# A four-stage graph network on one core: row extremes taken of negated, scaled scores, two results kept in PSUM, all low halves of attention rows on VectorE

## The chip, the cores and the metric

One core of a Trainium2 chip runs the whole program. The metric is device microseconds of one launch. The kernel before was timed three times: 1991.42, 1996.66 and 1997.31 us, median 1996.66 us.

## What is computed

Sixteen graphs of 512 nodes with 256 features go through four residual layers, each behind a layer norm and a ReLU: a hypergraph convolution pair (`F` below), a masked attention with 8 heads of 64 whose weights get the adjacency and exp(-adjacency) added (`A`), a pairwise-tanh attention normalised by its row sum and multiplied by the degree, and a mean aggregation with a ReLU (both in `B`). Cut to the lines the change touches:

```python
dots = einsum('bhid,bhjd->bhij', q, k) * scale          # layer 2
dots = where(mask, dots, -big)
attn = softmax(dots, axis=-1) * 0.33
...
A = exp(A) * A_shape                                    # layer 3
A = A / sum(A, axis=-1) * sum(A_shape, axis=-1)         # row sum, then degree
out = A @ x @ w
...
agg = einsum('bij,bjf->bif', adj, x) / maximum(deg, EPS)  # layer 4
out = relu(x @ W_left.T + agg @ W_right.T);  x = x + out
```

## The kernel before

Each graph passes three stages, F, A and B, and the program is a software pipeline: in a "part" F runs on one graph, A on the graph before and B on the one before that. There are 18 parts. Part 0 has F alone, part 1 F and A, parts 2 to 15 all three, part 16 A and B, part 17 B alone. No engine is synchronised at a part's end; semaphores say what waits for what.

Every engine works off a list of tasks in program order, and a task is a few instructions. The table `ORDER` (L109) fixes the merge of several streams per engine by letters: V, Q, S, M, E, H, L, W, T, P, N and O are streams of stage A (value tiles, later query/key tiles, scores, maxima, exponentials, high halves, low halves, odd low halves, turns, products with V, head scalings, output rows), I is the scale-and-negate of the maxima, F is stage F, J, K, B are streams of stage B. There is one string per engine for parts with F and A, one for F, A and B, one for A and B.

Attention works in 16 pair tiles per graph (`score` k, L1298): TensorE makes the scores of two heads for 128 rows into two of three PSUM banks `psS`. VectorE (`max_`, L996) adds the mask, writes the rows to SBUF and keeps their maxima; `bias` (L1010) turns the two maxima into -scale*max; ScalarE (`exp`, L727) makes exp(scale*row+bias) with the row sum; ScalarE (`high`, L741) rounds the pair to 16 bits; the rest, row minus high half, is subtracted by VectorE for even k (`low`, L1017) and by GpSimd for odd k (`low`, L550). SyncE's queue turns both halves by DMA (`turn`, L449), and TensorE multiplies them with V (`pv`, L1313). `rows` and `pieces` have three slots each.

All other products share four PSUM banks in turn: `claim` (L1169) makes TensorE wait until the product four uses earlier has been read, by the semaphores in `freed` (L350). The task names that the steps below use: `ht`, `dn`, `m`, `u`, `w1`, `gt`, `z`, `m2`, `x1`, `h1t`, `qk` of stage F, in that order, each waiting for the evacuation of the one before by ScalarE (high half) and VectorE (low half); `at`, `gz`, `wo`, `h2t`, `y`, `sb`, `o2`, `h3t`, `zp`, `agg` of stage B. Layer norms are statistics on VectorE, four small instructions on GpSimd (`ln_scales`, L510) and the application on ScalarE (`h0`, `ln1_apply`, `h1`, `h2`, `h3`). GpSimd's other work is the subtraction and two sums of `h0` (L532), `gexp` (L544), `pair_exp` (L569) and `olow` (L557).

`o2` on VectorE (L1077) takes a reciprocal of the row sum out of the bank into `rden`, multiplies it by `deg` (both in SBUF), and uses it to scale the product. `agg` (L1087) scales the last product and adds, into `hb` in SBUF; `result` (L1092) applies the ReLU and adds `xb`, from and to SBUF.

Of the kernel before, what the change touches and what calls it, by code (L numbers as in the profile page):

```python
# [57 lines left out]
def tiles(name, count, behind=None):  # L58

    tasks = []  # L60
    for t in range(count):
# [68 lines left out]
    "AB": {  # L130
        "sp": ("JJJJTXTTTTTTTTTTTTTTTOOBXOO"),
        "pool": ("GWKKKFWKWBWWBBWBBBWWOOFOOFFF"),
        "act": ("VFVFEEFQHEVEQFHJFVEFJFQEHEEJHQEEHEEFQJHEFEHEZFFEFQFHFFBZEEFBBFHEEBBFBFEBFFHFBEBBZHEE"
                "HFFBFFZEBEHEGEEHEHBBBEEBHBBBFOFOOFOFFFF"),
        "dve": ("MFMIVFMVMFIMMQLVQFMIMIMVMFFKQIFBLKMMMMBBIIQLQMKFMBBILKBMBFBFFFBMNIFMMFMIMQFBFIBBFLFB"
                "FFBBFMFMFFFFBFFFIBNBMLBFMFMIFFMFFFBMMBBILBFFBFBIBBBNMMLBIBFBNFBFBBBBBBFF"),
        "pe": ("VFFSVSQSVQFJFSFJVQSBKJPSFFKQSBJQPBSKPKBFSFFFFFPFFFZFFFQFZFPSSBFPBBBBFBPFBSFSZPFFBSBZ"
                "PFSPBFBPSFPBPBBBBFBFFPPFBPBFBB"),
# [51 lines left out]
def gnn_kernel(nc, x, adj, nodemask, W1, b1, gamma, beta, W2, b2, Wqkv, Wout, bout, w, a, W3, out):  # L190
    with ExitStack() as ctx:
# [63 lines left out]
        smax = sb("smax", [P, ROW_SLOTS, 2])  # L255
        nbias = sb("nbias", [P, ROW_SLOTS, 2])
# [76 lines left out]
        nbias_done = sem("nbias_done")  # L333
        exp_done = sem("exp_done")
        high_done = sem("high_done")
        low_done = [sem(f"low_done{i}") for i in range(2)]
# [18 lines left out]
                 "agg": (by_dve, 4)}  # L355
# [140 lines left out]
        def _(pool):  # L496
# [53 lines left out]
            def low(b, k):  # L550

                n = b.nth(PAIR_TILES, k)
                pool.wait_ge(high_done, b.nth(PAIR_TILES, k + 1))
                pool.tensor_tensor(pieces[:, n % PIECE_SLOTS, 1], rows[:, n % ROW_SLOTS],  # L554
                                   pieces[:, n % PIECE_SLOTS, 0], ALU.subtract).then_inc(low_done[1], 1)

# [275 lines left out]
        def _(dve):  # L832
# [163 lines left out]
            def max_(b, g):  # L996
# [4 lines left out]
                if e == 0 and b.nth(PAIR_TILES, k) >= ROW_SLOTS:  # L1001
                    freed_by = b.nth(PAIR_TILES, k) - ROW_SLOTS
                    dve.wait_ge(low_done[freed_by % 2], freed_by // 2 + 1)
# [426 lines left out]
```

## Time and profile before

| what | value |
|---|---|
| median of 3 runs | 1996.66 us |
| profiled execution, its own time | 1991.16 us |
| its span, first to last instruction | 1989.4 us |
| TensorE busy | 1852.2 us, 93% |
| ScalarE busy | 1557.5 us, 78% |
| VectorE busy | 1476.1 us, 74% |
| GpSimd busy | 808.8 us, 41% |

The profiled execution is 5.5 us under the median of the runs. The page gives busy time per engine, the span in 40 slices, the chain of work that ended last, the costliest groups by line and the DMA issues. Beside the page the trace was asked for stretches (busy time of each engine in a window), for waits (who waited for whom), for groups by line and shape, and for the timeline of an engine in a window. The parts 2 to 15 repeat every 114.75 us; one of them, from 887.5 to 1002.25 us, is read throughout, and its neighbours where a step lies across its end.

### The profile page before, as it was taken

The numbers are of one execution on the slowest core, as the hardware profiler recorded it, in microseconds if no ns is written. First come the engines' busy times: TensorE is split into PE (matmuls) and PEld (weight loads), VectorE is DVE, ScalarE is ACT, GpSimd is POOL, SyncE is SP. The second block draws the span as 40 slices with busy tenths as digits, with TensorE's granted clock in tenths as the row PEclk, the third lists the DMA queues.
The fourth block names the chain that finished last, engine by engine and source line by source line (L and its number), as shares of the span: only waits on it lengthen the run. The fifth ranks groups of instructions, "written<-read, shape, count | busy, mean of one in ns | idle before, by whom it ended". The sixth has DMA issues, their size and how long they took to land.

```text
span 1989.4 us, 46615 instructions
## 1 busy us (share of the span) xinstructions
PE 1852.2 (93%) x16542; PEld 1269.4 (64%) x16542; DVE 1476.1 (74%) x3708; ACT 1557.5 (78%) x3065; POOL 808.8 (41%) x733
## 2 busy tenths in 40 slices
PE   4588999999999999999999999999999999999766
PEld 3346676666766666666766666676666667676554
DVE  4486887868687786868788786878878687887622
ACT  3487897979798797979889797978979797897722
POOL 2132534535343443534353353545345354434321
PEclk9899999999999999999999999999999999999888
DMA  5146656575475656556565655546565565656520
GB/s 126 33 70 112 137 93 134 92 126 107 90 139 94 140 91 140 86 103 129 86 145 92 140 88 123 105 84 142 97 140 91 124 104 83 143 99 116 103 64 11
DMA packets 671988, 210.07 MB, mean 106 GB/s; under 512 B 634640, under 2 KB 654736, under 8 KB 671760
## 3 DMA queue, kind: packets, MB, share of 16 engines
q1 hardware_dynamic: 671760, 207.09, 54.6%
q8 instruction: 135, 2.21, 0.5%
q14 instruction: 93, 0.76, 0.1%
HBM read 47.62 MB, written 8.39 MB: 28 GB/s over the span
## 4 chain that ended last, share of the span: by engine, by line
PE 64%; ACT 13%; DVE 12%; issue 7%; SPq 1%; POOL 1%; DMA 1%; ACTq 0%; DVEq 0%; POOLq 0%
PE bank L1181 18%; PE psS L1309 6%; PE bank L1336 6%; PE bank L1243 5%; PE psO L1327 5%; PE bank L1389 5%; ACT rows L737 4%; PE bank L1345 4%; PE bank L1261 3%; DVE pieces L1021 2%; DVE rden L1082 2%; PE bank L1271 2%; PE bank L1353 2%; PE bank L1208 2%; DVE xb L1084 1%
## 5 line engine op out<-in xcount | busy, mean ns | idle before, releaser
L554 POOL TENSOR_TENSOR pieces<-rows,pieces 128x1024 f16<-128x1024 f32 x128 | 273.6, 2137 | 407.8 <-ACT pieces L750 407.8
L737 ACT ACTIVATE rows<-rows,nbias,escale 128x512 f32<-128x512 f32 x512 | 411.4, 806 | 8.9 <-DVE nbias L1014 8.8
L1007 DVE CUSTOM_DVE_ANT_0 rows<-psS,mbias 128x512 f32<-128x512 f32 x512 | 342.0, 685 | 54.2 <-PE psS L1309 26.7
L750 ACT ACTIVATE pieces<-rows 128x1024 f16<-128x1024 f32 x256 | 267.9, 1053 | 2.5
L1327 PEld LDWEIGHTS psO<-vs,pt 128*128 128x128 f16 x6144 | 205.4, 98 | 40.9 <-issue 14.1
L1327 PE MATMUL psO<-vs,pt 128*128 128x64 f16 x6144 | 214.4, 193 | 3.0 <-DMA pt<-pieces 2.6
L1309 PE MATMUL psS<-qk 64*128 64x512 f16 x1536 | 210.4, 379 | 6.7 <-DVE smax L1007 5.9
L1181 PE MATMUL bank<-cols,wqks 128*128 128x512 f16 x768 | 185.1, 385 | 3.7 <-DVE cols L992 2.8
L548 POOL TENSOR_TENSOR th<-th,adjb 128x512 f32<-128x512 f32 x64 | 91.0, 1431 | 217.6 <-ACT th L767 217.6
L1021 DVE TENSOR_TENSOR pieces<-rows,pieces 128x1024 f16<-128x1024 f32 x128 | 157.4, 1229 | 16.6 <-ACT pieces L750 16.6
L572 POOL TENSOR_TENSOR th<-th,adjb 128x512 f32<-128x512 f32 x64 | 87.3, 1366 | 120.3 <-ACT th L801 120.3
L1181 PEld LDWEIGHTS bank<-cols,wqks 128*128 128x128 f16 x768 | 71.9, 99 | 95.1 <-issue 19.1
L1374 PE MATMUL bank<-yz,th 128*128 128x257 f32 x512 | 122.2, 392 | 7.4 <-POOL th L572 7.4
L560 POOL TENSOR_TENSOR opiece<-orow,opiece 128x512 f16<-128x512 f32 x64 | 76.4, 1204 | 115.0 <-ACT opiece L759 115.0
L1389 PE MATMUL bank<-yz,adjb 128*128 128x256 f32 x512 | 119.6, 382 | 0.9 <-ACT hb L819 0.9
L1336 PE MATMUL bank<-zs,th 128*128 128x256 f32 x512 | 119.7, 381 | 0.0
L1309 PEld LDWEIGHTS psS<-qk 64*128 64x128 f16 x1536 | 55.1, 94 | 100.6 <-issue 66.9
L1243 PE MATMUL bank<-w2t,rbuf 128*128 128x256 f32 x512 | 118.2, 385 | 1.0 <-ACT rbuf L681 1.0
L977 DVE SCALAR_TENSOR_TENSOR qk<-bank,wback,qk 128x512 f16<-128x512 f32 x128 | 95.8, 748 | 25.7 <-ACT qk L710 24.1
L1374 PEld LDWEIGHTS bank<-yz,th 128*128 128x128 f32 x512 | 96.4, 193 | 27.8 <-POOL th L572 8.1
L710 ACT ACTIVATE qk<-bank,wback 128x512 f16<-128x512 f32 x128 | 86.8, 678 | 26.7 <-PE bank L1181 26.7
L1243 PEld LDWEIGHTS bank<-w2t,rbuf 128*128 128x128 f32 x512 | 94.9, 190 | 18.9 <-issue 5.9
(183 smaller groups left out, 4139.9 us busy)
## 6 DMA issues: line engine op xcount, KB each, us to landing
rbuf<-in_adj_dram SPq DMA_DIRECT2D x16, 1024.0 KB, 6.3
adjb<-in_adj_dram SPq DMA_DIRECT2D x64, 256.0 KB, 3.5
xs<-in_x_dram SPq DMA_DIRECT2D x16, 512.0 KB, 4.8
pt<-pieces SPq DMA_TRANSPOSE x512, 3.2
out_dram<-hb SPq DMA_DIRECT2D x16, 512.0 KB, 3.2
mrow<-in_nodemask_dram SPq DMA_DIRECT2D x16, 64.0 KB, 7.2
th<-in_L_gnn_W_dram SPq DMA_DIRECT2D x2, 512.0 KB, 9.1
adjb<-in_L_gnn_W_qkv_dram SPq DMA_DIRECT2D x4, 256.0 KB, 5.2
```

Of the source, the lines that this page charges most:

```text
L554: pool.tensor_tensor(pieces[:, n % PIECE_SLOTS, 1], rows[:, n % ROW_SLOTS], pieces[:, n % PIECE_SLOTS, 0], ALU.subtract).then_inc(low_done ...
L737: act.activation(rows[:, slot, e, :], rows[:, slot, e, :], ACT.Exp, bias=nbias[:, slot, e:e + 1], scale=escale[:, b.slot, t:t + 1], accum_ ...
L750: act.activation(pieces[:, n % PIECE_SLOTS, 0], rows[:, n % ROW_SLOTS], ACT.Copy).then_inc(high_done, 1)
L1007: dve.tensor_tensor_reduce(rows[:, slot, e, :], psS[b.nth(2 * PAIR_TILES, g) % 3][:], mbias[:, b.slot], 1.0, -3.4e38, ALU.add, ALU.max, sm ...
L1021: dve.tensor_tensor(pieces[:, n % PIECE_SLOTS, 1], rows[:, n % ROW_SLOTS], pieces[:, n % PIECE_SLOTS, 0], ALU.subtract).then_inc(low_done[ ...
L1181: last = pe.matmul(out_, stationary(i, f), moving(j, f), start=(n == 0), stop=(n == len(steps) - 1))
L1243: last = pe.matmul(out_[:, 0:D], rbuf[:, t, h * P:(h + 1) * P], w2t[:, h, :], start=(h == 0), stop=(h == HD - 1))
L1309: last = pe.matmul(psS[(first + e) % 3][:], qk16[half, 0, i, p, t * P:(t + 1) * P], qk16[half, 1, j, p, :], start=(n == 0), stop=(n == len ...
L1327: last = pe.matmul(to, pt[:, n % TURNED_SLOTS, i, e, j, :], vs[:, j, 2 * p + e, c, :], start=(m == 0), stop=(m == len(steps) - 1))
L1336: last = pe.matmul(out_[:, 0:D], th[:, t, j * P:(j + 1) * P], zs[:, j, :], start=(j == 0), stop=(j == NT - 1))
L1374: last = pe.matmul(out_[:, 0:D + 1], th[:, t, j * P:(j + 1) * P], yz[:, j, 0:D + 1], start=(j == 0), stop=(j == NT - 1))
L1389: last = pe.matmul(out_[:, 0:D], adjb[:, t, j * P:(j + 1) * P], yz[:, j, 0:D], start=(j == 0), stop=(j == NT - 1))
```

## The change

The maxima: `max_` now multiplies the sum of score and mask by a per-row factor of -scale (the tile `escale` holds that instead of +scale) and keeps the minimum, so that `exp` can take the minimum as its bias and -1 as its scale. `bias` and its semaphore go, on VectorE 16 tasks per graph. `low` is a VectorE task for all 16 pair tiles and GpSimd has none. `o2` writes the reciprocal into a free column of the bank and multiplies it from there by `deg`. `agg` writes its sum back into its bank and `result` reads it there; the bank is free only after `result`. `ORDER` is new for every engine, and the parts with F and A, with all three and with A and B now take the same strings, with the tasks of the missing stage left out.

```diff
 STREAMS = {
-    "I": ("A", tiles("bias", PAIR_TILES)),
...
-    "L": ("A", [("low", k) for k in range(0, PAIR_TILES, 2)]),
-    "W": ("A", [("low_odd", k) for k in range(1, PAIR_TILES, 2)]),
+    "L": ("A", tiles("low", PAIR_TILES)),
...
     "FAB": {
-        "sp": ("JJJJXTXTTTTTTTTTTTTTTTOOBOO"),
-        "pool": ("KWKKKGFWFBWWBBWBBFWBWWFOOFOO"),
-        "act": ("VVVEEQHEEVQJHQJJEEHEEJFEFGEFHHFFEQEZHQFEEQHFFFBZZZFBBEEHFEEBBBBHBFBEEBHEFBFFBEHEEFHF"
-                "FFEEHEEHFFBFFBEFEBHFFEFEBHBBBFOFOFOFFO"),
-        "dve": ("VMMVIMMIVQMMLVIQMMQMKIBMKFIKLFBFBMBMBKBFBLIMBMQBFIMQMFQFFFFFFNLIMMFIBMBMFBMBBBIMLIMF"
-                "BBBMBFFFFFIFFFMNMBLBBBBIBMMIBBBMLMFFMMFIFIBNFBFFLFFFFFFFFFFNBFBBFBBBBBFF"),
-        "pe": ("VVSVSQSVQJSQJBSJKKJKSFFBPFFBKBFQPSZQQSFPPFSFFZZZFBBSFPSBBBBBSFPPSFFFPBBBPSBFPFFFSPFF"
-               "FSFBPFBFPFFBBFFFFBBPPBPFBBFBFF"),
+        "sp": ("JJJXJTXTTTTTTTTTTTTTTTOOBOO"),
+        "pool": ("KKKGKFBFBBBBFBFOOFOO"),
+        "act": ("VVEEVVHQEJEJQHEQEEJEHGJFFFHEFEHQZEEFZQHEEQEFHFFFBZZFBBEHFEBBEBBEHBEHFBBFEEBFHFBEEFHF"
+                "FFFEEHEFEFHBFEFBBEHEFFEFFHBBBBFOFFOFOFO"),
+        "dve": ("VMVMMMVVMMLQMMQLQMFKBFKMKBLBBBFKMBBMBQLBMFLMMQMNFQFFFFFFFLMLFBBMMMFLBBBBMMLFFBBBBFFF"
+                "MFFLFFMNBMLBBBBBMMBLBBMMFMLLMFFFNBBMFFFFLLFFFFFFFFFNBBBFBBFBBBFF"),
+        "pe": ("VVSVSVSQJQJSQBSJKSKJFKBFBFKFBQZPZFSQSQPPPFFFFSZZFBBSFPBBBBSBFFPFPSFPBSBBBPSFFFPFPSFF"
+               "SFFPBBFFFFPBBFFFFBBPPBPFBBFBFF"),
     },
...
-                 "agg": (by_dve, 4)}
+                 "agg": ({"agg": sum_done}, 4)}
...
-                act.activation(escale[:, b.slot], mcol8[:], ACT.Copy, scale=DIM_HEAD ** -0.5).then_inc(mask_done, 1)
+                act.activation(escale[:, b.slot], mcol8[:], ACT.Copy, scale=-DIM_HEAD ** -0.5).then_inc(mask_done, 1)
...
-                act.wait_ge(nbias_done, b.nth(PAIR_TILES, k + 1))
+                act.wait_ge(by_dve["max"], b.nth(2 * PAIR_TILES, g + 1))
...
-                act.activation(rows[:, slot, e, :], rows[:, slot, e, :], ACT.Exp, bias=nbias[:, slot, e:e + 1],
-                               scale=escale[:, b.slot, t:t + 1],
+                act.activation(rows[:, slot, e, :], rows[:, slot, e, :], ACT.Exp, bias=lowest[:, slot, e:e + 1],
+                               scale=-1.0,
                                accum_out=esum[:, p % 2, t, e:e + 1]).then_inc(exp_done, 1)
...
-                dve.tensor_tensor_reduce(rows[:, slot, e, :], psS[b.nth(2 * PAIR_TILES, g) % 3][:], mbias[:, b.slot], 1.0, -3.4e38,
-                                         ALU.add, ALU.max, smax[:, slot, e:e + 1]).then_inc(by_dve["max"], 1)
+                dve.tensor_tensor_reduce(rows[:, slot, e, :], psS[b.nth(2 * PAIR_TILES, g) % 3][:], mbias[:, b.slot],
+                                         escale[:, b.slot, k % NT:k % NT + 1], 3.4e38,
+                                         ALU.add, ALU.min, lowest[:, slot, e:e + 1]).then_inc(by_dve["max"], 1)
...
-                dve.reciprocal(rden[:, s], bank_of(b, "o2", t)[:, D:D + 1]).then_inc(rden_done, 1)
+                dve.reciprocal(bank_of(b, "o2", t)[:, D + 1:D + 2], bank_of(b, "o2", t)[:, D:D + 1]).then_inc(rden_done, 1)
...
-                dve.tensor_tensor(rden[:, s], rden[:, s], deg[:, b.index % 3, s], ALU.mult).then_inc(rden_done, 1)
+                dve.tensor_tensor(rden[:, s], bank_of(b, "o2", t)[:, D + 1:D + 2], deg[:, b.index % 3, s], ALU.mult)\
+                    .then_inc(rden_done, 1)
...
-                dve.scalar_tensor_tensor(hb[:, t, :], bank_of(b, "agg", t)[:, 0:D], rdeg[:, b.index % 3, t:t + 1],
+                dve.scalar_tensor_tensor(bank_of(b, "agg", t)[:, 0:D], bank_of(b, "agg", t)[:, 0:D], rdeg[:, b.index % 3, t:t + 1],
                                          hb[:, t, :], ALU.mult, ALU.add).then_inc(by_dve["agg"], 1)
...
-                dve.scalar_tensor_tensor(hb[:, t, :], hb[:, t, :], 0.0, xb[:, t, :], ALU.max, ALU.add)\
+                dve.scalar_tensor_tensor(hb[:, t, :], bank_of(b, "agg", t)[:, 0:D], 0.0, xb[:, t, :], ALU.max, ALU.add)\
                     .then_inc(sum_done, 1)
```

## Rows read from the trace of the kernel before

**Rows 1.** Stretch of one steady part: length, busy time per engine, TensorE clock, DMA.
```profile
887.50:1002.25 114.75, 113.14 (x1031) 77.90 (x1030) 90.58 (x230) 96.13 (x190) 50.24 (x45) 1.00 0.58 112
```
**Rows 2.** Waits of TensorE, whole span: line, released by, total us, times, longest.
```profile
PE bank L1236 <- DVE xb L1084: 21.7, 14, 1.6
```
**Rows 3.** Timeline, 961 to 966 us: start, us, engine, line, tiles, [idle before].
```profile
961.34 0.16 DVE L1082 TENSOR_TENSOR rden<-rden,deg 128x1 f32<-128x1 f32 x1
...
962.58 1.91 DVE L1082 TENSOR_TENSOR rden<-rden,deg 128x1 f32<-128x1 f32 x1
...
962.32 2.16 POOL L554 TENSOR_TENSOR pieces<-rows,pieces 128x1024 f16<-128x1024 f32 x1 [4.37 <-ACT pieces L750]
...
965.15 0.63 PE L1236 MATMUL bank<-ident,rbuf 128*128 128x128 f32 x4 [1.55 <-DVE xb L1084]
```
**Rows 4.** Groups by line and shape, one part: count, busy us, mean ns, idle before.
```profile
L554 POOL TENSOR_TENSOR pieces<-rows,pieces 128x1024 f16<-128x1024 f32 x8 | 17.1, 2136 | 24.0 <-ACT pieces L750 24.0
...
L1021 DVE TENSOR_TENSOR pieces<-rows,pieces 128x1024 f16<-128x1024 f32 x8 | 9.7, 1218 | 1.1 <-ACT pieces L750 1.1
...
L1007 DVE CUSTOM_DVE_ANT_0 rows<-psS,mbias 128x512 f32<-128x512 f32 x32 | 21.4, 684 | 2.8 <-PE psS L1309 1.4 <-POOL pieces L554 1.3
...
L1014 DVE TENSOR_SCALAR nbias<-smax,escale 128x2 f32<-128x2 f32 x16 | 4.6, 289 | 0.1
...
L1094 DVE SCALAR_TENSOR_TENSOR hb<-hb,xb 128x256 f32<-128x256 f32 x4 | 3.4, 864 | 0.0
...
L1082 DVE TENSOR_TENSOR rden<-rden,deg 128x1 f32<-128x1 f32 x4 | 2.4, 596 | 0.1
```
**Rows 5.** Timeline, 909 to 912 us, VectorE and GpSimd.
```profile
909.77 1.22 DVE L1021 TENSOR_TENSOR pieces<-rows,pieces 128x1024 f16<-128x1024 f32 x1
...
910.13 1.99 POOL L548 TENSOR_TENSOR th<-th,adjb 128x512 f32<-128x512 f32 x1 [3.91 <-ACT th L767]
```
**Rows 6.** Timeline, 897 to 903 us, ScalarE, VectorE and TensorE.
```profile
897.32 0.80 ACT L737 ACTIVATE rows<-rows,nbias,escale 128x512 f32<-128x512 f32 x1
...
898.68 0.67 ACT L710 ACTIVATE qk<-bank,wback 128x512 f16<-128x512 f32 x1
899.25 0.58 ACT L766 ACTIVATE adjb<-bank 128x512 f32<-128x512 f32 x1
...
899.61 0.74 DVE L977 SCALAR_TENSOR_TENSOR qk<-bank,wback,qk 128x512 f16<-128x512 f32 x1
...
902.30 0.82 PE L1309 MATMUL psS<-qk 64*128 64x512 f16 x6
```
**Rows 7.** Timeline, 917 to 925 us, ScalarE, GpSimd and TensorE.
```profile
917.64 0.60 ACT L637 ACTIVATE hrow<-xs,nmr,rstd 128x256 f32<-128x256 f32 x1 [0.87 <-POOL nmr L523]
...
921.76 2.07 POOL L536 TENSOR_TENSOR hz<-hrow,hz 128x1024 f16<-128x1024 f32 x1 [2.07 <-ACT hz L637]
...
918.98 0.86 PE L1327 MATMUL psO<-vs,pt 128*128 128x64 f16 x24
...
920.53 0.83 PE L1181 MATMUL bank<-wvo,cols 128*128 128x256 f16 x6
...
924.63 0.28 PE L1208 MATMUL bank<-hz,hmat 128*128 128x258 f16 x1
```
**Rows 8.** Timeline, 931 to 935 us, VectorE and TensorE.
```profile
931.69 0.48 DVE L936 SCALAR_TENSOR_TENSOR mm<-bank,binv,mm 128x256 f16<-128x256 f32 x1 [0.16 <-ACT mm L645]
...
932.55 1.89 PE L1219 MATMUL bank<-htm,mm 128*128 128x512 f16 x8
```
**Rows 9.** Timeline, 953 to 962 us, VectorE, ScalarE and TensorE.
```profile
953.34 1.16 DVE L1014 TENSOR_SCALAR nbias<-smax,escale 128x2 f32<-128x2 f32 x1
...
958.38 2.91 ACT L675 ACTIVATE rbuf<-rbuf,nmr,rstd 128x512 f32<-128x512 f32 x4
...
961.34 0.66 PE L1236 MATMUL bank<-ident,rbuf 128*128 128x128 f32 x4
```
**Rows 10.** Stretch of part 1, columns as in the first group.
```profile
104.50:199.00 94.50, 80.64 (x809) 49.00 (x808) 71.03 (x174) 76.05 (x149) 31.28 (x26) 0.96 0.57 96
```

More of the change, by code:

```diff
@@ new lines @@
+        "pool": ("KKKGKFBFBBBBFBFOOFOO"),
+        "act": ("VVEEVVHQEJEJQHEQEEJEHGJFFFHEFEHQZEEFZQHEEQEFHFFFBZZFBBEHFEBBEBBEHBEHFBBFEEBFHFBEEFHF"
+                "FFFEEHEFEFHBFEFBBEHEFFEFFHBBBBFOFFOFOFO"),
+        "dve": ("VMVMMMVVMMLQMMQLQMFKBFKMKBLBBBFKMBBMBQLBMFLMMQMNFQFFFFFFFLMLFBBMMMFLBBBBMMLFFBBBBFFF"
+                "MFFLFFMNBMLBBBBBMMBLBBMMFMLLMFFFNBBMFFFFLLFFFFFFFFFNBBBFBBFBBBFF"),
+        "pe": ("VVSVSVSQJQJSQBSJKSKJFKBFBFKFBQZPZFSQSQPPPFFFFSZZFBBSFPBBBBSBFFPFPSFPBSBBBPSFFFPFPSFF"
+                "SFFPBBFFFFPBBFFFFBBPPBPFBBFBFF"),
@@ L129 @@
     },
     "AB": {
[L131 to L138, printed above, removed]
+        "sp": ("JJJXJTXTTTTTTTTTTTTTTTOOBOO"),
@@ new lines @@
+        "pool": ("KKKGKFBFBBBBFBFOOFOO"),
+        "act": ("VVEEVVHQEJEJQHEQEEJEHGJFFFHEFEHQZEEFZQHEEQEFHFFFBZZFBBEHFEBBEBBEHBEHFBBFEEBFHFBEEFHF"
+                "FFFEEHEFEFHBFEFBBEHEFFEFFHBBBBFOFFOFOFO"),
+        "dve": ("VMVMMMVVMMLQMMQLQMFKBFKMKBLBBBFKMBBMBQLBMFLMMQMNFQFFFFFFFLMLFBBMMMFLBBBBMMLFFBBBBFFF"
+                "MFFLFFMNBMLBBBBBMMBLBBMMFMLLMFFFNBBMFFFFLLFFFFFFFFFNBBBFBBFBBBFF"),
+        "pe": ("VVSVSVSQJQJSQBSJKSKJFKBFBFKFBQZPZFSQSQPPPFFFFSZZFBBSFPBBBBSBFFPFPSFPBSBBBPSFFFPFPSFF"
+                "SFFPBBFFFFPBBFFFFBBPPBPFBBFBFF"),
@@ L254, in gnn_kernel @@
         rows = sb("rows", [P, ROW_SLOTS, 2, NODES])
-        smax = sb("smax", [P, ROW_SLOTS, 2])
-        nbias = sb("nbias", [P, ROW_SLOTS, 2])
+        lowest = sb("lowest", [P, ROW_SLOTS, 2])
         pieces = sb("pieces", [P, PIECE_SLOTS, 2, 2, NODES], F16)
@@ L332, in gnn_kernel @@
         shared_done = sem("shared_done")
-        nbias_done = sem("nbias_done")
         exp_done = sem("exp_done")
         high_done = sem("high_done")
-        low_done = [sem(f"low_done{i}") for i in range(2)]
+        low_done = sem("low_done")
         einv_done = sem("einv_done")
@@ L458, in turn @@
                     if part == 1:
-                        sp.wait_ge(low_done[n % 2], n // 2 + 1)
+                        sp.wait_ge(low_done, n + 1)
                         sp.sem_inc(sp_went, 1)
@@ L548, in gexp @@
                 pool.tensor_tensor(tile, tile, adjb[:, t, :], ALU.add).then_inc(shared_done, 1)
[L550 to L555, printed above, removed]
             def olow(b, t):
@@ L572, in pair_exp @@
                 pool.tensor_tensor(th[:, t, :], th[:, t, :], adjb[:, t, :], ALU.mult).then_inc(pair_done, 1)
-            walk("pool", {("F", "ln0"): ln_scales("ln0", 0), ("F", "mask"): mask, ("F", "h0"): h0, ("B", "gexp"): gexp, ("A", "orow"): olow, ("A", "low_odd"): low,
+            walk("pool", {("F", "ln0"): ln_scales("ln0", 0), ("F", "mask"): mask, ("F", "h0"): h0, ("B", "gexp"): gexp, ("A", "orow"): olow,
                              ("F", "ln1"): ln_scales("ln1", 0), ("F", "ln2"): ln_scales("ln2", 0),
@@ L1001, in max_ @@
                 if e == 0 and b.nth(PAIR_TILES, k) >= ROW_SLOTS:
[L1002 to L1003 removed]
+                    dve.wait_ge(low_done, b.nth(PAIR_TILES, k) - ROW_SLOTS + 1)
                 if k == 0:
@@ L1124, in _ @@
                 ("F", "w1"): w1, ("F", "z"): z, ("F", "m2"): m2, ("F", "x1"): x1, ("F", "qk"): qk, ("A", "qk"): qk,
-                ("A", "v"): v, ("A", "max"): max_, ("A", "bias"): bias, ("A", "low"): low,
+                ("A", "v"): v, ("A", "max"): max_, ("A", "low"): low,
                 ("A", "heads"): heads, ("B", "gz"): gz_, ("B", "wo"): wo_, ("F", "deg"): deg_, ("B", "y"): y,
```

18 lines of the change are left out of this document (2 added, 16 removed).

## The prediction

> **What bounds the kernel now.** I read the page first, then stretches, then waits, then timelines around the one wait that is left. The stretch of one steady part shows TensorE busy for 113.14 of 114.75 us at a granted clock of 1.00 (its upper level, 2.4 GHz), with ScalarE at 96, VectorE at 91 and GpSimd at 50 us [rows 1]. So a steady part can lose at most what TensorE waits in it, and no other engine can be the bound by its sum. The waits of TensorE show what that is: 21.7 us in 14 waits, one in each of the 14 parts that hold all three stages, and always the same, a `gt` transpose (L1236) that claims a PSUM bank which `o2` on VectorE (L1084) has not released [rows 2]. The timeline says why. The multiply of `o2` by `deg` (L1082), 128x1 numbers, takes 0.16 us where nothing is in its way. The last one of the part takes 1.91 us: it starts at 962.58, GpSimd's low half (L554) runs from 962.32 to 964.48, and the multiply ends at 964.49. TensorE then starts 1.55 us late [rows 3]. VectorE waited for the GpSimd instruction to end, both reading SBUF.
>
> The rule of the Trainium skill for this is in "SBUF — State Buffer", section "Who interferes with whom": a VectorE instruction with two SBUF inputs and a GpSimd instruction that reads SBUF can't run together, and the second to start waits for all of the first. The row agrees (1.91 us, ending 0.01 us after GpSimd).
>
> **Part by part: instructions.** Per steady part, on VectorE: eight more low halves by 1.218 us are +9.7 us. Sixteen `bias` by 0.289 are -4.6 us. Four multiplies that read a bank instead of `rden` fall from 0.596 to the free 0.16, -1.7 us. Four `result` by 0.864 should fall to about the 0.48 of an instruction of 256 elements with one bank operand, -1.5 us [rows 3, 4, 8]. Net +1.9, so 92.5 of 113 us: it stays covered by TensorE, with 20 us to spare; without that cover it would be 1.9 us a part. GpSimd loses eight by 2.136, -17.1 us [rows 4], which is worth nothing by itself, since it had 64 us free, but nothing of it can stand in the way of the last multiply any more. The multiply is also safe in a second way: one of its operands now comes from PSUM.
>
> On the same point the Trainium skill speaks against the change: "Perfetto Trace Analysis", section "Optimizing Scalar/DVE Operations", gives a VectorE instruction about 60 ns of access overhead on SBUF and 125 ns on PSUM. By that page the eight moved instructions would cost an estimated 0.5 us more per part, on an engine with 20 us of room; the sum goes by the rows above.
>
> The minimum with a per-row factor has no row: the same instruction with constants is what runs today. From below it costs the same, from above twice; I take the same, since operands, shape and passes are unchanged. `exp` keeps its shape, and each one now waits for its own minimum rather than for the pair's `bias`.
>
> A bank of `agg` is now held until `result`. Who waits for that is `h1t` 1 and the first `qk` on TensorE. `result` comes one VectorE instruction after `agg` in the new list, and between `agg` 1 and `h1t` 1 TensorE still has `agg` 2. I cost it at 0; if that cover were gone it would be one `result`, 0.48 us. On SyncE's queue the fourth load of the B stage's matrix goes behind the next graph's load; TensorE reads that fourth tile last of the four, behind `gz` 1, so 0.
>
> **Part by part: the order.** The wait goes, and what is late next has to be read from the new lists. A chain's slack in the old list is the gap between its last instruction and TensorE's next one; I correct it by the tasks that the new list puts on either side. ScalarE's instructions start about 0.1 us before the one ahead has ended (898.68 + 0.67 against 899.25) [rows 6], so `exp` counts 0.8, `qk` 0.57, one of the two of `at` 0.48, `zv` 0.4. On TensorE a score counts 0.75, `pv` 0.75, `zv` 0.7 by the same allowance [rows 6, 7].
>
> 1. `qk` 1,1 to `score` 4. Old slack: VectorE's low half ends at 900.35, the score starts at 902.30, 1.95 us [rows 6]. The new ScalarE list puts `at` 0 and `at` 1 (1.92 us) ahead of that `qk`; TensorE has the same tasks ahead of the score. Slack 0: stall 0 to 0.1, I take 0.1.
> 2. `h0` to `m` 0. GpSimd's difference ends at 923.83, `m` starts at 924.63, 0.80 us [rows 7]. New on ScalarE ahead of `h0`: two `exp`, `qk` 2,1, `zv` 0, 2.6 us. New on TensorE: `zv` 1 and two `pv` in, one score out, 1.4 us. Slack -0.4, or +0.45 if the 0.87 us that `h0` waited for its scale [rows 7] is gone because it now starts later. Stall 0 to 0.4, I take 0.2.
> 3. `m` to `u` 0. 932.17 to 932.55, 0.38 us [rows 8]. ScalarE has one `exp` and one `qk` less between `h0` and the last `m`, 1.37 us gained; TensorE has two `pv` and a score less there, 2.25 us lost, and 0.1 more after it. Slack -0.4, less what it already waited at `m` 0. Stall 0 to 0.4, I take 0.2.
> 4. `w1` to `gt` 0 through the layer norm. The application ends at 961.29, the transpose starts at 961.34: no slack today [rows 9]. On VectorE a `bias` of 1.16 us (GpSimd held it too) goes [rows 9], and a low half of 1.22 comes in between two statistics. A high half (some 0.95) moves ahead of the last ReLU on ScalarE, and the last `pair_exp` on GpSimd, behind which the scales queue, moves with it. TensorE gets one more score, 0.75, to hide that. Stall 0 to 0.7, I take 0.1.
>
> At `gt` 3, where the wait is today, the multiply is 1.75 us shorter, and TensorE has `pv` 9 and a score more than before between the last `o2` and it. No stall.
>
> These make 0.6 us a part, 0 to 1.6, against 1.55 today. Over 14 parts: 14 x (1.55 - 0.6) = 13.3 us won, ends 21.7 and -0.7.
>
> **Parts 1 and 16** lose their own lists. No engine is full there: in part 1 ScalarE is busy for 76 of 94.5 us, VectorE for 71 [rows 10], so VectorE's 1.9 us have cover. What an order is worth there no row tells; the ends are some two fifths of ScalarE's 18.5 idle us on each side, -8 and +8 us for both parts. In part 16 the new ScalarE list no longer puts the last high half behind `zp` 0, and the last GpSimd low halves and `bias` leave the attention chain; I take -2. Parts 0 and 17 have the same tasks in nearly the same order: 0.
>
> **The sum.** 1991.16 (span 1989.4) - 13.3 - 2 = 1976. The profiled execution lies 5.5 us under the median 1996.66, and the executions shown lie near 1991 or near 1997; a median of the changed kernel may land in either group, so I add 2: **1978 us**.
>
> **Rivals.**
> - *The wait only moves.* The four slacks above all end at their bad side, 1.6 us a part. For it: none of the four has more than 0.1 us of slack on paper. Against: each stall on TensorE gives the later chains time. Steady parts as today: 1991 - 2 + 2 = 1991, say 1986 to 1998.
> - *Slower: VectorE's low halves now block GpSimd.* The eight moved ones read two SBUF tiles, so they hold up GpSimd as GpSimd held up the multiply. It does happen: the low half from 909.77 to 910.99 overlaps a `gexp` that starts at 910.13 and takes 1.99 us [rows 5]. If one falls on the difference behind `h0` and one on the last `pair_exp` of the part, each adds up to 1.22 us to a chain without slack: 0.6 + 2.4 = 3.0 us a part, 14 x (3.0 - 1.55) = +20 us, 1991 + 20 = 2011. It decides from the point where a low half starts within 1.2 us ahead of either. Against: in the new VectorE list low half 4 lies five tasks ahead of `m` 0 and low half 5 behind the last `m`; low half 9 does lie near the `pair_exp`.
> - *Parts 1 and 16 lose 8 us* by the common lists, the steady parts win as forecast: 1978 + 10 = 1988.
> - *The instruction is not what it was.* The minimum with a per-row factor takes twice as long: +21.4 us of VectorE [rows 4], 92.5 + 21.4 = 113.9 us a part. That is as much as TensorE needs, and with waits of VectorE's own it becomes the bound; it decides from some 0.6 us more per instruction. At 2 us a part over today it gives 1991 + 28 = 2019.
>
> The same rule of the skill, "SBUF — State Buffer", section "Who interferes with whom", is what the slower rival would be by; [rows 5] agree, 1.99 us.
>
> **How the numbers follow.** Forecast 0.55 (1960 to 1988), wait moves 0.20, GpSimd blocked 0.12, parts 1 and 16 0.09, instruction slower 0.04. 0.3% of 1996.66, about what a measurement can tell, is 6 us: faster means under 1990.7, slower over 2002.7. Faster: nearly all of the forecast, 0.54, some of the moved wait, 0.07, and half of the third, 0.05, 0.66. Slower: 0.16. The rest, 0.18, is the same. The range 1960 to 2002 runs from all four stalls at 0 and parts 1 and 16 at their better end (1991.2 - 21.7 - 8 = 1961) to the moved wait with parts 1 and 16 at their worse end and the median in the upper group; outside it lie the second and fourth rival, 0.16.
>
> **What would show it.** Right: the wait of L1236 on L1084 is gone from all 14 parts; the multiply of `o2` takes 0.16 us every time; `result` about 0.48; VectorE some 92 us a part, GpSimd 33; the period 113.8 us instead of 114.75; new waits of TensorE, if any, at `score` 4, `m` 0, `u` 0 and `gt` 0. Wrong: a period of 114.7 with these four at 0.3 to 0.7 (the first rival), GpSimd instructions on `h0` or `pair_exp` of 3 us beside a low half (the second), minima over 0.75 us (the last).

## The result, and the profile after

The changed kernel takes 1968.78 us (median of 4 runs, 1964.79 to 1973.23) against 1994.67 us for the kernel before on the same chip. The ratio is 0.9872, 95% interval 0.9843 to 0.99: 1.3% faster. The prediction was 1978 us with a range of 1960 to 2002 us, so the time lies inside the range. It had a steady part of 113.8 us; the steady part takes 113.02 us.

The first view is the stretch of one steady part, columns as in [rows 1].

```profile
884.43:997.45 113.02, 113.02 (x1032) 78.15 (x1030) 94.47 (x222) 93.19 (x191) 32.01 (x38) 1.00 0.57 114
```

The second is the waits of the weight loads (PEld, the loads of TensorE's stationary operand) over the 14 steady parts: us in total, times, longest.

```profile
PEld bank L1218 <- ACT rbuf L663: 5.9, 14, 0.4
PEld bank L1201 <- DVE mm L924: 3.7, 14, 0.3
```

TensorE has no idle time left in this part, and the wait of [rows 2] is gone from all 14 (two of them have a late score, 1.8 us together). What else is left shows only at the loads: `gt` 0 (L1218) behind the layer norm and `u` 0 (L1201) behind `mm`, 0.42 and 0.26 us a part. The timeline of the spot of [rows 3]:

```profile
954.97 2.93 ACT L663 ACTIVATE rbuf<-rbuf,nmr,rstd 128x512 f32<-128x512 f32 x4 [0.36 <-POOL nmr L519]
...
958.15 1.29 PEld L1218 LDWEIGHTS bank<-ident,rbuf 128*128 128x128 f32 x12 [0.42 <-ACT rbuf L663]
...
959.18 0.16 DVE L1063 TENSOR_TENSOR rden<-bank,deg 128x1 f32<-128x1 f32 x1
...
960.22 0.63 PE L1218 MATMUL bank<-ident,rbuf 128*128 128x128 f32 x4
```

The last multiply takes 0.16 us, and the fourth group of transposes starts without a wait. Groups by line and shape in the same part, as in [rows 4]; the last of them is `exp`:

```profile
L994 DVE CUSTOM_DVE_ANT_0 rows<-psS,mbias,escale 128x512 f32<-128x512 f32 x32 | 23.2, 745 | 1.5 <-PE psS L1291 1.2 <-issue 0.2
L1002 DVE TENSOR_TENSOR pieces<-rows,pieces 128x1024 f16<-128x1024 f32 x16 | 19.4, 1222 | 0.2 <-ACT pieces L738 0.2
...
L1076 DVE SCALAR_TENSOR_TENSOR hb<-bank,xb 128x256 f32<-128x256 f32 x4 | 1.6, 414 | 0.0
...
L1063 DVE TENSOR_TENSOR rden<-bank,deg 128x1 f32<-128x1 f32 x4 | 0.6, 157 | 0.1
...
L725 ACT ACTIVATE rows<-rows,lowest 128x512 f32<-128x512 f32 x32 | 22.9, 719 | 2.5 <-DVE lowest L994 2.5
```

Low halves, multiply and `result` (0.41 us) came out as forecast. Two rows did not: the minimum takes 745 ns instead of the 684 of [rows 4], and `exp` 719 ns instead of 805. The same group of the kernel before:

```profile
L737 ACT ACTIVATE rows<-rows,nbias,escale 128x512 f32<-128x512 f32 x32 | 25.7, 805 | 0.2 <-DVE nbias L1014 0.2
```

**Where the 20.8 us between the two profiled executions went** (spans 1989.4 and 1968.6; borders are the first `qk` product, and the first product with V's weights in part 16):

| stretch | before | after | difference |
|---|---|---|---|
| part 0 | 102.25 | 105.28 | +3.0 |
| part 1 | 92.38 | 96.23 | +3.9 |
| 14 steady parts | 1611.01 | 1588.47 | -22.5 |
| parts 16 and 17 | 183.76 | 178.62 | -5.1 |

Part 0 is scatter: it takes 101.6 to 108.7 us in the executions shown below, whatever the kernel. Part 1 has the same products before and after; its stretch before, then after, columns as in [rows 1]:

```profile
102.25:194.63 92.38, 78.52 (x801) 48.18 (x801) 70.28 (x173) 75.37 (x148) 30.31 (x26) 0.96 0.55 93
```

```profile
105.28:201.51 96.23, 81.83 (x800) 50.26 (x801) 75.75 (x165) 73.14 (x148) 13.14 (x18) 0.91 0.56 95
```

Of the 3.9 us that it lost, 3.3 are longer busy time of TensorE, at a mean granted clock of 0.91 instead of 0.96 (1 is its upper level, 2.4 GHz, and 0.5 the lower, 1.2 GHz).

The same border, the first product with V's weights, gives the steady part of every kernel below: it is the time from one such product to the next.

### The profile page after: what moved, and what is told of

Same layout as the page of the kernel before. It is cut to its first block, busy times and chain, and to the rows that moved or that the text cites. A ratio compares the mean times of both kernels' runs of the same rounds, so it can differ in the third digit from the quotient of the medians.

```text
span 1968.6 us, 46359 instructions
## 1 busy us (share of the span) xinstructions
PE 1856.6 (94%) x16542; PEld 1277.1 (65%) x16542; DVE 1540.1 (78%) x3580; ACT 1510.7 (77%) x3065; POOL 518.1 (26%) x605
## 4 chain that ended last, share of the span: by engine, by line
PE 85%; issue 3%; DVE 1%; ACT 1%; DMA 1%; POOL 1%; SPq 0%; DVEq 0%; ACTq 0%; POOLq 0%
PE bank L1163 25%; PE psS L1291 9%; PE psO L1309 8%; PE bank L1356 6%; PE bank L1318 6%; PE bank L1225 6%; PE bank L1371 5%; PE bank L1327 4%; PE bank L1201 3%; PE bank L1243 2%; PE bank L1253 2%; PE bank L1335 2%; PE bank L1218 1%; PE bank L1190 1%; PE bank L1234 1%
## 5 line engine op out<-in xcount | busy, mean ns | idle before, releaser
L725 ACT ACTIVATE rows<-rows,lowest 128x512 f32<-128x512 f32 x512 | 367.0, 719 | 46.7 <-DVE lowest L994 46.7
L994 DVE CUSTOM_DVE_ANT_0 rows<-psS,mbias,escale 128x512 f32<-128x512 f32 x512 | 370.6, 745 | 26.7 <-PE psS L1291 20.2
L1002 DVE TENSOR_TENSOR pieces<-rows,pieces 128x1024 f16<-128x1024 f32 x256 | 311.1, 1223 | 4.9 <-ACT pieces L738 4.9
L510 POOL TENSOR_TENSOR vpe<-moments,eps_tile 128x4 f32<-128x4 f32 x80 | 16.1, 201 | 647.3 <-DVE moments L904 647.3
L561 POOL TENSOR_TENSOR th<-th,adjb 128x512 f32<-128x512 f32 x64 | 82.6, 1303 | 308.0 <-ACT th L789 308.0
L544 POOL TENSOR_TENSOR th<-th,adjb 128x512 f32<-128x512 f32 x64 | 81.3, 1271 | 216.9 <-ACT th L755 216.9
L1356 PE MATMUL bank<-yz,th 128*128 128x257 f32 x512 | 123.2, 394 | 7.9 <-POOL th L561 7.9
L1318 PE MATMUL bank<-zs,th 128*128 128x256 f32 x512 | 124.0, 385 | 0.0
L1356 PEld LDWEIGHTS bank<-yz,th 128*128 128x128 f32 x512 | 97.0, 194 | 28.7 <-POOL th L561 8.5
```

The source lines that it names most:

```text
L1002: dve.tensor_tensor(pieces[:, n % PIECE_SLOTS, 1], rows[:, n % ROW_SLOTS], pieces[:, n % PIECE_SLOTS, 0], ALU.subtract).then_inc(low_done, 1)
L1318: last = pe.matmul(out_[:, 0:D], th[:, t, j * P:(j + 1) * P], zs[:, j, :], start=(j == 0), stop=(j == NT - 1))
L1356: last = pe.matmul(out_[:, 0:D + 1], th[:, t, j * P:(j + 1) * P], yz[:, j, 0:D + 1], start=(j == 0), stop=(j == NT - 1))
```

## The experiments

The theory at first was that the steady gain is the multiply's wait, that the PSUM operand or the free GpSimd would each be enough for it, and that the new order only has to avoid new stalls. The rivals were that the order carries the gain, or the shorter way through ScalarE. All ratios are to the kernel before, on the same chip.

| kernel | ratio (95%) | steady part, us |
|---|---|---|
| before | 1 | 114.75 |
| e1: bank operand of `o2` | 0.988 (0.9856 to 0.9904) | 113.02 |
| e2: `agg` in its bank | 1.0039 (1.0024 to 1.0054) | 115.39 |
| e3: minima | 0.9811 (0.9789 to 0.9832) | 112.40 |
| e10: minima, `exp` scaled from a column | 0.9851 (0.9836 to 0.9866) | 113.00 |
| e9: minima and bank operand | 0.982 (0.9805 to 0.9835) | 112.40 |
| e11: e9 and all low halves on VectorE | 1.0112 (1.0096 to 1.0127) | 116.26 |
| e8: all new operations, old order | 1.0178 (1.0158 to 1.0198) | 116.90 |
| the changed kernel | 0.9872 (0.9843 to 0.99) | 113.02 |
| e4: changed, `o2` from SBUF | 0.9883 (0.9866 to 0.99) | 113.02 |
| e5: changed, `exp` scaled from a column | 0.9973 (0.9962 to 0.9984) | 114.16 |
| e6s: changed, odd low halves on GpSimd, `o2` from SBUF | 0.9982 (0.9972 to 0.9992) | 114.36 |
| e13: e9, three-stage strings in part 16 | 0.978 (0.9764 to 0.9797) | 112.40 |

### One part at a time, in the old order

**e1, the bank operand alone:**

```diff
-                dve.reciprocal(rden[:, s], bank_of(b, "o2", t)[:, D:D + 1])
+                dve.reciprocal(bank_of(b, "o2", t)[:, D + 1:D + 2], bank_of(b, "o2", t)[:, D:D + 1])
...
-                dve.tensor_tensor(rden[:, s], rden[:, s], deg[:, b.index % 3, s], ALU.mult)
+                dve.tensor_tensor(rden[:, s], bank_of(b, "o2", t)[:, D + 1:D + 2], deg[:, b.index % 3, s], ALU.mult)
```

> The kernel before, with one edit: the reciprocal of o2 goes into the bank and the multiply by deg reads it there. Order, biases and GpSimd's low halves stay. Theory (the steady wait is the multiply's own, and one operand in PSUM is enough even while GpSimd's low half runs beside it): the last multiply takes 0.16 us, the wait of the gt transposes is gone, a steady part takes 113.1 to 113.4 us instead of 114.75, the ratio to the kernel before is 0.988 to 0.991. Rival (the gain of the change comes from its new order, or from GpSimd being free): the period stays over 114.3, ratio 0.996 to 1.0, with the multiply at 1.9 us or a new wait of 1 us or more elsewhere.

Measured: 0.988, 113.02 us a part, the wait gone. Its timeline at the same spot:

```profile
961.00 2.18 POOL L554 TENSOR_TENSOR pieces<-rows,pieces 128x1024 f16<-128x1024 f32 x1 [4.37 <-ACT pieces L750]
...
961.29 0.16 DVE L1082 TENSOR_TENSOR rden<-bank,deg 128x1 f32<-128x1 f32 x1
```

GpSimd's low half starts 0.29 us ahead of the multiply, as it does by 0.26 us in [rows 3], and the multiply takes 0.16 us instead of 1.91. One operand in PSUM is enough. That is what the Trainium skill says in "SBUF — State Buffer", section "Who interferes with whom": a VectorE instruction with at most one SBUF input, outside the modes in which it uses two ports, doesn't contend with GpSimd. This small edit gives as much as the whole change.

**e2, `agg` in its bank alone:**

```diff
+                dve.scalar_tensor_tensor(bank_of(b, "agg", t)[:, 0:D], bank_of(b, "agg", t)[:, 0:D], ...
...
+                dve.scalar_tensor_tensor(hb[:, t, :], bank_of(b, "agg", t)[:, 0:D], 0.0, xb[:, t, :], ALU.max, ALU.add)
...
-                 "agg": (by_dve, 4)}
+                 "agg": ({"agg": sum_done}, 4)}
```

> The kernel before, with one edit: agg writes into its bank, result reads it there, and the bank is free after result. Theory (result becomes shorter off the path, the longer hold of the bank is covered): result 0.48 us instead of 0.86, no new wait of TensorE at h1t or qk, period 114.75 as before, ratio 0.998 to 1.002. Rival (the bank comes free too late): waits of 0.5 us a part at the product that claims agg's bank, ratio 1.003 to 1.005.

Measured: 1.0039 and 115.39 us; the rival holds. Waits of TensorE in the steady parts:

```profile
PE bank L1236 <- DVE xb L1084: 21.6, 14, 1.6
PE bank L1181 <- DVE hb L1094: 6.4, 13, 0.5
```

The second line is new: a product that claims `agg`'s bank waits 0.5 us for `result`. In the old order the longer hold has no cover. The changed kernel has no such wait, so its order supplies it.

**e3, the minima alone** (order without the bias letters):

```diff
-                act.wait_ge(nbias_done, b.nth(PAIR_TILES, k + 1))
+                act.wait_ge(by_dve["max"], b.nth(2 * PAIR_TILES, g + 1))
...
-                act.activation(... bias=nbias[:, slot, e:e + 1],
-                               scale=escale[:, b.slot, t:t + 1],
+                act.activation(... bias=smax[:, slot, e:e + 1],
+                               scale=-1.0,
...
-                dve.tensor_tensor_reduce(... mbias[:, b.slot], 1.0, -3.4e38,
-                                         ALU.add, ALU.max, smax[:, slot, e:e + 1])
+                dve.tensor_tensor_reduce(... mbias[:, b.slot],
+                                         escale[:, b.slot, k % NT:k % NT + 1], 3.4e38,
+                                         ALU.add, ALU.min, smax[:, slot, e:e + 1])
```

> The kernel before with the minima of negated, scaled scores alone: no bias tasks, exp with scale -1 and the minimum as bias; order else the same, odd low halves on GpSimd, o2 in SBUF. Theory (this part only makes VectorE's and ScalarE's sums smaller, and the wait is elsewhere): exp 0.72 us and minimum 0.745 us as in the changed kernel, the gt wait on o2's scale stays at 1 to 2 us a part, the period 114.3 to 114.8, ratio 0.996 to 1.0. Rival (the shorter chain through ScalarE carries the gain): period 113.0 to 113.5, ratio 0.988.

Measured: 0.9811, 112.40 us. My theory fell: this part alone beats the whole change. One part's stretch:

```profile
984.72:1097.12 112.40, 112.40 (x1031) 78.12 (x1030) 87.47 (x214) 93.25 (x190) 50.60 (x45) 1.00 0.61 114
```

The timeline around the last multiply:

```profile
1058.55 0.16 DVE L1074 TENSOR_TENSOR rden<-rden,deg 128x1 f32<-128x1 f32 x1
...
1058.88 2.14 POOL L553 TENSOR_TENSOR pieces<-rows,pieces 128x1024 f16<-128x1024 f32 x1 [4.25 <-ACT pieces L748]
```

In this run VectorE comes to the last multiply 1.24 us earlier in the part (73.83 us after its start instead of 75.07), GpSimd to its low half only 0.65 earlier. So the multiply, still with two SBUF operands, ends 0.17 us before the low half starts: the wait is dodged by timing. And the layer norm comes early enough (which e10 below puts down to the shorter `exp`) that `gt` 0 waits for it in 2 parts only, while it did in each part before. Waits of the weight loads in the 14 parts, of e3 and then of the kernel before:

```profile
PEld bank L1228 <- ACT rbuf L673: 0.8, 2, 0.5
```

```profile
PEld bank L1236 <- ACT rbuf L675: 6.5, 14, 0.5
```

The second line is 0.46 us a part. TensorE has no wait of its own there, so this time lies inside the 113.14 us that count as busy; the same products take 112.40 us when nothing is late.

**e9, minima and bank operand together:** e3 with the edit of e1.

```diff
-                dve.tensor_tensor(rden[:, s], rden[:, s], deg[:, b.index % 3, s], ALU.mult)
+                dve.tensor_tensor(rden[:, s], bank_of(b, "o2", t)[:, D + 1:D + 2], deg[:, b.index % 3, s], ALU.mult)
```

> The kernel before with two parts of the change: the minima (as in the run with the minima alone) and o2's reciprocal in the bank. Odd low halves on GpSimd, order as before without the bias letters. Theory (the two are independent: with the minima alone the last multiply ends 0.17 us ahead of GpSimd's low half, so nothing is left for the bank operand to win): steady part 112.4 us, ratio to the kernel before 0.979 to 0.983, multiply 0.16 us in all 64 cases. Rival (their gains add up): a steady part under 112.2, ratio under 0.977.

Measured: 0.982, 112.40 us. The theory holds: both remove the same wait, so their gains don't add. All 64 multiplies take 0.16 us here; in e3 the longest took 1.1.

**e10, minima with `exp`'s scale from a column:**

```diff
-                               scale=-1.0,
+                               scale=minus_one[:, 0:1],
```

> The run with the minima alone (order of before, odd low halves on GpSimd, o2 in SBUF), with exp's scale of -1 read from a column of SBUF. Theory (in the old order ScalarE's slack isn't needed, the gain there comes from the bias tasks that are gone from VectorE's way to the layer norm): exp 0.80 us, steady part 112.4 to 113.0, ratio to the kernel before 0.980 to 0.987. Rival (as in the new order, the shorter exp carries the gain): steady part 113.5 to 114.3, ratio 0.990 to 0.997.

Measured: 0.9851, 113.00 us, the top end of the theory. Of the minima's 2.35 us a part, 1.75 come without the shorter `exp`, and 0.6 are the shorter `exp`. The theory's mechanism is not what shows, though: the application of the layer norm ends no earlier than in the kernel before (73.82 us after the part's start, against 73.78). What is gone is the multiply's wait: it starts at 74.24 us instead of 75.07, 0.6 ahead of GpSimd's low half. Whether that is due to the missing `bias` tasks, or to each `exp` waiting for its own minimum alone, was not separated. `exp` over the whole run (shortest, median, longest ns):

```profile
L735 ACT ACTIVATE rows<-rows,smax,minus_one x512: 797/803/838, 113.5 to 1863.6; 128x512 f32<-128x512 f32 x171
```

The wait of the weight loads that comes back with it, in the 14 parts:

```profile
PEld bank L1228 <- ACT rbuf L673: 9.9, 14, 1.0
```

### Operations and order apart

**e8, every new operation in the old order** (bias letters dropped, an `L` put into VectorE's strings where GpSimd had started each odd low half):

```diff
     "FAB": {
-        "pool": ("KWKKKGFWFBWWBBWBBFWBWWFOOFOO"),
+        "pool": ("KKKKGFFBBBBBFBFOOFOO"),
```

> All the new operations (minima, bank operands, 16 low halves on VectorE), with the order of the kernel before: the bias letters dropped, the odd low halves put into VectorE's list where GpSimd started them. Theory (operations carry the gain, the order only has to avoid new stalls): no wait of gt on o2, period 113.0 to 113.6, ratio 0.985 to 0.991. Rival (the order carries it): period 114.2 or more, ratio 0.995 or more, with waits of TensorE behind VectorE's added low halves, above all on the path from w1 to gt 0.

Measured: 1.0178, 116.90 us. The theory fell and the rival holds: in the old order the same operations make the kernel slower.

**e11, the same without `agg` in its bank,** which is e9 with the odd low halves on VectorE:

```diff
-                 "agg": ({"agg": sum_done}, 4)}
+                 "agg": (by_dve, 4)}
```

> The run with minima and bank operand in the old order, with one more part of the change: the odd low halves on VectorE. It is the run of all new operations in the old order without agg in its bank. Theory (in the old order agg's bank costs 0.6 us a part and the low halves the rest of what that run lost): steady part 116.0 to 116.5 against 112.4, part 1 some 3 us longer, ratio to the kernel before 1.010 to 1.015. Rival (agg's bank and the other new operations only collide together): 112.4 to 114.0, ratio 0.98 to 0.995.

Measured: 1.0112, 116.26 us, and part 1 takes 94.5 us. The theory holds. Moving eight low halves costs 3.86 us a part (112.40 to 116.26), and `agg`'s bank 0.64 more (116.90), as alone. Waits of TensorE in e11:

```profile
PE psS L1291 <- DVE lowest L994: 20.3, 29, 0.8
PE bank L1318 <- DVE xb L1023: 9.8, 14, 0.7
PE psO L1309 <- DVE orow L1015: 5.3, 14, 0.7
PE bank L1190 <- DVE qk L965: 4.4, 14, 0.6
```

All four are products that wait for VectorE, 2.8 us a part. It is busy for 97.6 of 116.2 us in such a part and has room by its sum, but low halves stand in its queue ahead of the minima and the evacuation `xb` that TensorE waits for. Another 0.8 us a part shows at the weight loads of `m` 0, behind `h0`'s difference on GpSimd:

```profile
PEld bank L1190 <- POOL hz L532: 10.9, 14, 1.1
```

That difference takes 2.68 to 3.04 us in all 14 parts, against 2.07 in [rows 7], and it starts while a low half runs on VectorE, as here:

```profile
1055.03 1.21 DVE L1002 TENSOR_TENSOR pieces<-rows,pieces 128x1024 f16<-128x1024 f32 x1
...
1055.48 2.68 POOL L532 TENSOR_TENSOR hz<-hrow,hz 128x1024 f16<-128x1024 f32 x1 [4.15 <-ACT hz L625]
```

It goes the other way too: the low half ahead of `xb` starts 0.16 us after a `gexp` on GpSimd and takes 2.19 us instead of 1.22. In the steady parts of the changed kernel neither happens: the difference takes 2.07 us at most, a low half 1.28. So the new order is what pays for the low halves: all new operations take 116.90 us in the old and 113.02 in the new one.

**e4, the changed kernel with `o2`'s reciprocal in SBUF again:**

```diff
-                dve.tensor_tensor(rden[:, s], bank_of(b, "o2", t)[:, D + 1:D + 2], deg[:, b.index % 3, s], ALU.mult)
+                dve.tensor_tensor(rden[:, s], rden[:, s], deg[:, b.index % 3, s], ALU.mult)
```

> The changed kernel with o2's reciprocal back in SBUF, all low halves still on VectorE. Theory (without a GpSimd low half beside it the multiply has nothing to wait for): 0.16 us, steady part 113.0 as in the changed kernel, ratio 0.985 to 0.989. Rival (GpSimd's small instructions or the bank itself matter too): multiplies of 0.3 to 1.3 us, steady part 113.3 to 114.5.

Measured: 0.9883, 113.02 us, the multiply at 0.16 us (one of the 64 took 0.6). With GpSimd free of low halves the bank operand is worth nothing.

**e6s, the changed kernel with the odd low halves on GpSimd and `o2` in SBUF:**

```diff
-        "pool": ("KKKGKFBFBBBBFBFOOFOO"),
+        "pool": ("KKWKGKFWBFWWWBBBBFWBWWFOOFOO"),
```

> The changed kernel with the odd low halves back on GpSimd (its list takes them where their high halves are ready; VectorE's list drops them) and with o2's reciprocal back in SBUF. By the changed kernel's trace GpSimd's low half of pair tile 11 would run from about 958.9 to 961.0 and the last multiply starts at 959.2. Theory (the wait needs both, two operands in SBUF and a GpSimd low half beside them): that multiply takes 1.8 to 2.0 us again in most of the 14 steady parts, the transposes wait for o2's scale up to 1.5 us a part, steady part 113.5 to 114.6, ratio 0.990 to 0.999. Rival (the new order hides it): 113.0 or less, ratio 0.987 or less.

Measured: 0.9982, 114.36 us, in the range of the theory but for another reason, so it settles nothing about the multiply. Its timeline there:

```profile
969.28 0.16 DVE L1072 TENSOR_TENSOR rden<-rden,deg 128x1 f32<-128x1 f32 x1
...
969.37 2.16 POOL L551 TENSOR_TENSOR pieces<-rows,pieces 128x1024 f16<-128x1024 f32 x1 [3.99 <-ACT pieces L746]
```

The multiply starts 0.09 us ahead of the low half, so it is not held up. The loss is at `o2`'s products, which wait for `pair_exp` behind the low half that I had put in front of it. Waits of the weight loads in the 14 parts:

```profile
PEld bank L1364 <- POOL th L569: 18.5, 28, 0.9
```

That is 1.32 us a part, of the 1.34 lost against the changed kernel. What the place of that letter is worth was not tried.

**e5, the changed kernel with `exp`'s scale from a column:**

```diff
-                               scale=-1.0,
+                               scale=minus_one[:, 0:1],
```

> The changed kernel with exp's scale of -1 read from a column of SBUF instead of given as a constant. Theory (the constant is what made exp shorter, and the 2.8 us of ScalarE per part are the slack that kept the new order nearly free of waits): exp 0.80 us, ScalarE 96.0 us a part, weight-load waits behind the layer norm and the ReLU grow, steady part 113.2 to 113.7, ratio 0.988 to 0.994. Rival 1 (exp is shorter for another reason): 0.72 us and no difference. Rival 2 (the slack isn't needed): exp 0.80 us, steady part 113.0.

Measured: 0.9973, 1989.16 us, 114.16 us a part, beyond the range of the theory. `exp` goes from 713 to 807 ns (medians):

```profile
L725 ACT ACTIVATE rows<-rows,lowest,minus_one x512: 797/807/845, 112.0 to 1885.8; 128x512 f32<-128x512 f32 x171
```

Waits of the weight loads in the 14 parts; two lines have grown and two are new against the changed kernel:

```profile
PEld bank L1218 <- ACT rbuf L663: 8.7, 14, 0.6
PEld bank L1201 <- DVE mm L924: 6.3, 14, 0.5
PEld bank L1356 <- POOL th L561: 5.9, 14, 0.4
PEld bank L1190 <- POOL hz L532: 3.0, 14, 0.2
```

So 1.14 us of the changed kernel's 1.73 us a part hang on 94 ns of `exp`. All four chains pass through ScalarE, where 32 of these instructions stand in a part.

### A price and a better version

**e12, e9 with a constant as the minimum's factor** (the row mask is left out):

```diff
-                                         escale[:, b.slot, k % NT:k % NT + 1], 3.4e38,
+                                         -DIM_HEAD ** -0.5, 3.4e38,
```

> The run with minima and bank operand in the old order, with the minimum's factor a constant instead of a column of SBUF; it leaves out the row mask. Theory (the column costs the minimum its 60 ns, as a column costs exp its 90): minimum 0.685 us, VectorE 1.9 us a part less, TensorE's period unchanged at 112.4. Rival (the minimum, or the negation, is slower than a maximum by itself): 0.745 us.

Measured, in a single execution: a median of 685 ns for the minimum (746 in e9), VectorE 86.0 us a part instead of 87.5, the steady part still 112.40 us. The theory holds: the column costs VectorE 60 ns, not the minimum or the sign.

```profile
L1005 DVE CUSTOM_DVE_ANT_0 rows<-psS,mbias x512: 670/685/693, 110.7 to 1843.0; 128x512 f32<-128x512 f32 x171
```

**e13, e9 with its three-stage strings in the part with A and B too,** for each engine as here for SyncE:

```diff
     "AB": {
-        "sp": ("JJJJTXTTTTTTTTTTTTTTTTOOBXOO"),
+        "sp": ("JJJJXTXTTTTTTTTTTTTTTTOOBOO"),
```

> The run with minima and bank operand in the old order, with the strings of the three-stage parts used for the part with A and B too, as the changed kernel does. Theory (part 16 gains from the attention's tasks being earlier, as it did in the changed kernel, where parts 16 and 17 took 178.6 us after the first product with V's weights against 181.7 here): 2 to 4 us less, ratio to the kernel before 0.978 to 0.982. Rival (that gain belongs to the changed kernel's own strings): 181 to 184 us, no difference.

Measured: 1950.59 us, ratio 0.978, the fastest kernel here; its interval ends at 0.9797, where that of the changed kernel begins at 0.9843. Stretches from the first V product of part 16 to the end, of e9 and then of e13:

```profile
1773.22:1954.90 181.68, 135.28 (x1025) 92.27 (x1023) 85.66 (x205) 91.57 (x180) 51.17 (x45) 0.87 0.39 76
```

```profile
1773.00:1948.40 175.40, 131.23 (x1025) 91.57 (x1023) 83.82 (x205) 91.41 (x180) 52.57 (x45) 0.89 0.40 79
```

It takes 6.3 us less, more than I gave it. Sharing the three-stage strings is thus enough for a gain of the size that parts 16 and 17 of the changed kernel show; it doesn't need that kernel's own strings.

## Why the prediction was right, and where it was not

*What bounds the kernel.* Right that TensorE does and that the one wait was the multiply's; e1 shows the mechanism by itself. Wrong that 113.14 of 114.75 us can't shrink: the waits of the weight loads, which the prediction doesn't read, have 0.46 us a part at `gt` 0 in the kernel before, and four kernels with the old TensorE order run at 112.40. So a part could lose 2.35 us, not 1.55.

*Instructions on VectorE.* 94.47 us a part instead of 92.5. Low halves, biases, multiply and `result` measured as costed. The mis-sized term is the minimum: 61 ns more, 32 times, 2.0 us; it lies near the lower of my two ends. My reason, that its operands are unchanged, was wrong: the factor became a column, and e12 shows that the column is what costs. The same multiply takes 157 ns with a PSUM operand and 159 (median) with two free SBUF operands in e4, so the dearer access to PSUM that the Trainium skill states ("Perfetto Trace Analysis", section "Optimizing Scalar/DVE Operations") doesn't show in it.

*Covered by TensorE, so free.* This step failed as reasoning. I costed the eight moved low halves at their sum against VectorE's room of 20 us, and looked for danger to GpSimd. e11 shows 3.86 us a part from them in the old order, most of it by VectorE's own queue, and 0.8 by the danger that I had looked for. The new order took that back, which I had not credited to it.

*`agg`'s bank at 0.* True in the new order. In the old one it is the 0.48 us that I named for the case without cover (e2: 0.5 us, 0.64 in the period).

*`exp` keeps its shape, so its cost.* This is the step that failed most. Its shape is unchanged, but its scale went from a column to a constant: 805 to 719 ns. The Trainium skill has the price, in "ScalarE: Activation LUTs", section "What ACT_TABLE_LOAD costs": each per-partition operand of an activation adds about 93 ns. The runs agree (e5: 94 ns between medians, e3 against before: 93). The prediction did not weigh it, since it took the instruction for untouched.

*The four chains.* I took 0.1, 0.2, 0.2 and 0.1 us for `score` 4, `m` 0, `u` 0 and `gt` 0. Measured: 0, 0, 0.26 and 0.42 us of load waits, 0.68 in all against 0.6, which looks like a good estimate and is luck. It was made for an `exp` of 0.8 us. With that `exp`, in e5, the loads at these four wait for 0, 0.21, 0.45 and 0.62 us, 1.28 in all: twice my estimate, inside my bad end of 1.6. And `o2`'s product waits 0.42 us behind `pair_exp` (L1356), a chain that I didn't count. Together that is 1.70, about what the part of e5 stands above 112.40 (1.76). Two errors met: stalls too small by 1.1 us, and a shorter `exp` that removed about as much.

*The sum.* 14 parts gained 22.5 us instead of 13.3: the floor was some 0.8 us a part lower than I read it. Parts 1 and 16 with 17 gave -1.3 us against my -2, but as +3.9 and -5.1.

*Rivals.* "The wait only moves", 1991 us, is about what the chip gives for the kernel that I had described, with `exp` at its old cost: e5, 1989.16 us, though from a lower floor and with a fifth wait. It deserved more than 0.20. "GpSimd blocked" didn't happen in the changed kernel: `gexp` and `pair_exp` take 1.27 and 1.28 us, against the 1.99 of [rows 5]. In the old order it did, on the difference behind `h0` (e11). "Parts 1 and 16": part 1 did lose, and its lost list has a share in it. With the old list it takes 91.5 us in e9, and 94.5 (e11) and 95.9 (e8) once the low halves are on VectorE. With the new list it takes 97.1 us even with the odd low halves on GpSimd (e6s), and 96.2 to 98.4 in the other three kernels that have it. Each is one execution, and the granted clock differs between them, so I don't split the 3.9 us further. "The instruction is not what it was" was right in kind, 9% instead of 100%.

*What stays open.* Whether the new order without low halves on VectorE and with GpSimd's letters placed better would come under 112.40 was not tried. Nor is it shown whether 112.40 us is the floor of another TensorE order, or what the low halves cost at other places of the old one.

## What to carry to other kernels

When the bound engine is full, ask for the waits of its weight loads as well as of its matmuls: short lateness hides inside busy time, here 0.7 us of 113, and 0.46 of it show at one load. An edit that moves work to an engine with room is priced at the places in that engine's queue where someone waits behind it, not by the engine's sum. And test a bundle part by part: here one small edit gave the whole gain, one part alone gave more than all of them, and two parts cost what the new order had to win back.

## What the runs showed of the hardware that I had not expected

A factor read from a column of SBUF instead of a constant costs 94 ns on ScalarE's 128x512 `exp` (713 against 807 ns, the changed kernel against e5) and 60 ns on VectorE's 128x512 minimum with sum (685 against 746 ns, e12 against e9), each time with the same shapes and the same order.
